# A mixture-of-experts block on TensorE: expert 2's weight loads issued in the shared part, and TensorE's opening of the expert part moved into its unit loop

### What does this kernel compute?

```python
# shared part: per batch entry, 64 of the 256 outputs come from one chosen expert matrix
h = gelu(einsum('bnd,hd->bnh', x, fc1_w) + fc1_b)                   # HID = 1024
shared = einsum('bnh,sh->bns', h, fc2_w) + fc2_b                    # 192 columns
expert_x = einsum('bnh,bph->bnp', h, experts_w[idx]) + experts_b[idx][:, None, :]
xt = concatenate([shared, expert_x], -1).reshape(2048, 256)
# expert part: E = 8, TOP_K = 2, F = 1024
G, I = top_k(sigmoid(xt @ Wg), 2)
h = gelu(einsum('nd,edf->enf', xt, W1) + b1[:, None, :])
y = einsum('enf,efd->end', h, W2) + b2[:, None, :]
combine = zeros((2048, 8)).at[arange(2048)[:, None], I].add(G)
out = x + einsum('ne,end->nd', combine, y)
```

### What was edited?

In the queue of SyncE the two raw loads of expert 2 stand behind the x loads of the last two shared tiles. The loop over experts that held them is peeled by one, and its first round has no raw load. In TensorE's program the opening becomes `start_up`, in the branch of the three-tile body, taken in a first round of an outer loop of two that has one unit with a word made by hand (three tiles). The 18 rounds of idle products ahead of the wait on `table_ready` are gone; 4 rounds stand ahead of that wait and 2 behind it, where 4 stood behind it, and 16 idle products instead of 24 follow the transposes.

```diff
-            with sp.Fori(6, NV) as v:
+            for v in range(6, NV):
                 load_x(v)
+                load_raw(2, v - 6)
...
             def during(e):
-                lo = sp.value_load(first_i[0:1, bass.ds(e, 1)], min_val=0, max_val=MAXU - 2)
+                lo = 0 if isinstance(e, int) else sp.value_load(first_i[0:1, bass.ds(e, 1)], min_val=0,
+                                                                max_val=MAXU - 2)
...
-                for m in range(2):
-                    load_raw(e + 2, m)
+                if not isinstance(e, int):
+                    for m in range(2):
+                        load_raw(e + 2, m)
...
-            with sp.Fori(0, E - 2) as e:
+            during(0)
+            with sp.Fori(1, E - 2) as e:
                 during(e)
...
             pe.wait_ge(gelu_done, C * NV)
-            keep_clock(18)
...
-            pe.wait_ge(table_ready, 1)
+            units_of = Units(pe, "pe_word", JW * T_AT)
+            rounds = pe.alloc_register("rounds")
+            pe.reg_mov(rounds, 1)
+
+            def start_up():
+
+
+                keep_clock(4)
+                pe.wait_ge(table_ready, 1)
+                pe.reg_mov(rounds, unit_count(pe) - 1)
+                units_of.fetch(0)
+                first_tiles = units_of.take().tiles
+                keep_clock(2)
+                pe.wait_ge(w_ready[0], 2)
+                turn_x(NV, JW)
+                idle_products(16)
+                for c in range(BACK):
+                    open_unit(0, c, 0, first_tiles)
+                    idle_products(8, 1)
+                pe.wait_ge(y_evac, NV)
+
+            with pe.Fori(0, 2) as real:
+                with pe.Fori(0, pe.snap(rounds, min_val=1, max_val=MAXU - 1)) as i:
+                    this = units_of.take()
+                    n_tiles, next_tiles, e, e_next = this.tiles, this.next_tiles, this.expert, this.next_expert
+                    with pe.If(n_tiles < 3):
+                        with pe.If(n_tiles > 1):
+                            expert_unit(i, e, e_next, next_tiles, 2)
+                        with pe.Else():
+                            expert_unit(i, e, e_next, next_tiles, 1)
+                    with pe.Else():
+                        with pe.If(real > 0):
+                            expert_unit(i, e, e_next, next_tiles, 3)
+                        with pe.Else():
+                            start_up()
+
             units = unit_count(pe)
-            units_of = Units(pe, "pe_word")
-            first_tiles = units_of.take().tiles
-            keep_clock(4)
-            pe.wait_ge(w_ready[0], 2)
-            turn_x(NV, JW)
-            idle_products(24)
-            for c in range(BACK):
-                open_unit(0, c, 0, first_tiles)
-                idle_products(8, 1)
-            pe.wait_ge(y_evac, NV)
-
-            with pe.Fori(0, units - 1) as i:
...
```

More of the change, by code:

```diff
@@ L226, in adaln_ffn, with __init__ @@
         class Units:
-            def __init__(self, eng, name):
+            def __init__(self, eng, name, word=None):
                 self.eng = eng
                 self.held = eng.alloc_register(name)
-                self.fetch(0)
+                if word is None:
+                    self.fetch(0)
+                else:
+                    eng.reg_mov(self.held, word)
             def fetch(self, i):
```

### Where does the old version spend its time?

How to read it: one execution, slowest core, us unless ns; L and a number is a source line. 1 busy time by engine, 2 the same in 40 slices (tenths; PEclk the granted TensorE clock), 3 DMA queues, 4 the chain that set the end, 5 groups by cost and what they waited for, 6 DMA issues and landing times.

```text
span 406.0 us, 11466 instructions
## 1 busy us (share of the span) xinstructions
PE 365.5 (90%) x2995; PEld 359.0 (88%) x2996; DVE 229.6 (57%) x630; ACT 244.2 (60%) x524; POOL 119.8 (29%) x108
## 2 busy tenths in 40 slices
PE   6999989999987687399999699999999999999970
PEld 5999989999987687399999599999999999999960
DVE  3363775555656446356677755557655545567530
ACT  3555656656641067367779766678766666777520
POOL 2070642233334200043050443113433112305251
PEclk9689999999999899599999999999999999999995
DMA  7992315221112675942467773225832223303042
GB/s 225 322 358 60 116 38 163 63 80 54 55 41 88 195 212 158 337 79 53 138 148 222 158 193 64 38 41 143 209 66 53 41 38 66 66 0 39 3 50 26
DMA packets 33353, 45.66 MB, mean 112 GB/s; under 512 B 2762, under 2 KB 29714, under 8 KB 33170
## 3 DMA queue, kind: packets, MB, share of 16 engines
q1 hardware_dynamic: 25072, 35.28, 27.3%
q0 software_dynamic: 7584, 9.85, 15.2%
q10 hardware_dynamic: 674, 0.24, 0.5%
HBM read 31.87 MB, written 15.59 MB: 117 GB/s over the span
## 4 chain that ended last, share of the span: by engine, by line
PE 75%; DMA 6%; DVE 5%; issue 4%; ACT 2%; SPq 2%; ACTq 2%; POOL 1%; POOLq 0%; DVEq 0%
PE hps L637 24%; PE yps L645 22%; PE yps L474 11%; PE hps L463 11%; PE xps L483 4%; DMA raw<-in_L_ffn_W 3%; DMA wg_sb<-in_L_ffn_Wg 2%; ACT g L874 1%; DMA expert_rows<-fill 1%; PE rL L529 1%; POOL out_rows L446 1%; PE yps L502 1%; SPq L323 1%; SPq L324 0%; DVE same L972 0%
## 5 line engine op out<-in xcount | busy, mean ns | idle before, releaser
L935 DVE TENSOR_TENSOR hT<-g,hT 128x256 fp32r<-128x256 f32 (+1 forms) x200 | 91.9, 463 | 105.8 <-ACT hT L877 69.6
L637 PE MATMUL hps<-xT,w1s 128*128 (+1 forms) x816 | 135.2, 301 | 14.6 <-issue 7.3
L637 PEld LDWEIGHTS hps<-xT,w1s 128*128 128x128 f32 x816 | 115.7, 191 | 18.0 <-issue 16.0
L645 PE MATMUL yps<-w2s,hT 128*128 (+1 forms) x888 | 128.2, 283 | 0.5 <-DVE hT L935 0.5
L430 POOL DMA_INDIRECT out_rows<-ysb,yidx x39 | 65.0, 1666 | 188.5 <-DVE ysb L1155 181.2
L645 PEld LDWEIGHTS yps<-w2s,hT 128*128 128x128 f32 x888 | 116.6, 190 | 0.7 <-DVE hT L935 0.7
L874 ACT ACTIVATE g<-hps,biasT 128x256 f32<-128x256 f32 (+1 forms) x136 | 68.5, 503 | 54.0 <-PE hps L637 48.6
L877 ACT ACTIVATE hT<-g 128x256 fp32r<-128x256 f32 (+1 forms) x136 | 61.1, 449 | 4.3
L474 PE MATMUL yps<-fc2T,hT 128*128 (+1 forms) x384 | 57.1, 290 | 1.3 <-DVE rows L958 1.3
L463 PE MATMUL hps<-xT,fc1T 128*128 128x256 f32 x384 | 58.1, 292 | 0.1
L463 PEld LDWEIGHTS hps<-xT,fc1T 128*128 128x128 f32 x384 | 52.2, 199 | 0.4 <-ACT g L777 0.4
(11 more groups left out here) (135 smaller groups left out, 249.5 us busy)
## 6 DMA issues: line engine op xcount, KB each, us to landing
raw<-in_L_ffn_W SPq DMA_DIRECT2D x16, 1024.0 KB, 5.0
xu<-expert_rows SPq DMA_DIRECT2D x17, 397.5 KB
expert_rows<-fill SPq DMA_DIRECT2D x8, 397.5 KB, 5.1
xu<-in_x SPq DMA_DIRECT2D x8, 256.0 KB
raw<-in_L_cond_fc_w SPq DMA_DIRECT2D x3, 512.0 KB, 7.0
b2bc<-in_L_ffn_b SPq DMA_DIRECT2D x1, 1024.0 KB, 11.7
out_rows<-ysb,yidx POOLq DMA_INDIRECT x39
raw<-in_L_cond_fc_w SPq DMA_DIRECT2D x2, 256.0 KB, 7.5
```

Of the source, the lines that this page charges most:

```text
L637: mm = nc.tensor.matmul(hps[:, c % 2, 0:n_rows], w1s[:, a, k, c * P:(c + 1) * P], xT[:, bass.ds(v % 2, 1), b, k, 0:n_rows], start=(n == 0) ...
L645: mm = nc.tensor.matmul(yps[:, j, 0:D], hT[:, a, c, j * P:(j + 1) * P], w2s[:, bass.ds(slot, 1), b, c, :], start=(c == 0 and n == 0), stop ...
L935: nc.vector.tensor_tensor(hT[:, 1, c, 0:n_rows], g[:, c, 0:n_rows], hT[:, 0, c, 0:n_rows].bitcast(F32), ALU.subtract).then_inc(hsplit_done, 1)
```

### How long did it take before?

| | before |
|---|---|
| time, median of 3 (lowest to highest) | 405.25 us (404.57 to 405.29) |
| the profiled execution: its time, its span | 407.69 us, 406.0 us |
| PE busy | 365.5 us (90%) |
| ACT busy | 244.2 us (60%) |
| DVE busy | 229.6 us (57%) |
| POOL busy | 119.8 us (29%) |
| mean granted TensorE clock | 0.954 |
| share of the chain that ended last: PE; DMA | 75%; 6% |
| one-tile, two-tile and three-tile second product on PE (L645), busy | 128.2 us, x888 |
| first product of the experts on PE (L637), busy; idle before it | 135.2 us, x816; 14.6 us |

### What did the forecast say?

The prediction took the late w2 load of expert 2, with ScalarE and then TensorE waiting, to bound the kernel where the change acts. 4.8 + 2.0 - 1.0 = 5.8 us took 405.25 to 399.4 us, range 396.6 to 402.8.

### Faster or slower?

Faster: a run takes 1.5% less time than it did.

The changed kernel takes 399.49 us (median of 6 runs, 397.40 to 400.64), the kernel before 405.27 us (median of 6, 404.57 to 407.69). The ratio is 0.9851, with a 95% interval of 0.9815 to 0.9887. Measured once more beside 13 runs of the kernel before, it was 0.9801 (0.9734 to 0.9868).

What follows compares the result with a forecast made beforehand.

Steps and rivals of the forecast that it cites:

- The wait of 4.81 us then goes: After unit 0, ScalarE's idle time for the late w2 load of expert 2 disappears with early loads, gaining 4.8 us.
- the last 1.09 us of "issue": At TensorE's restart after unit 0, the 1.09 us of issue at 168.30 us was expected to stay.
- no net gain there: TensorE's opening loses most idle products; its clock may recover later and the jump back may cost a fetch; no gain counted.
- The clock: From 169.39 to about 173.4 us, a shorter pause may let TensorE keep its clock, saving some 2 us.
- ScalarE's own splits: In unit 1, without the slow stretch ScalarE used to catch up, its splits should cost about 1 us.
- The strongest way to the other side: Opening at half clock, jump back waits for instructions: unit 0 some 6 us later, about 406.5 us; slower by over 0.2%: 0.07.

### Why was the prediction right in its time and wrong in its reason?

The time was forecast as 399.4 us (396.6 to 402.8), faster with a chance of 0.88. It is 399.49 us, with a ratio of 0.9851 (0.9815 to 0.9887).

**The main cause.** In the kernel before, TensorE stood still for 6.83 us after the first unit of the expert part, and two things held it side by side: a late load and missing code. ScalarE could not go on, since it waited 4.81 us for the late w2 load of expert 2; its last gelu that TensorE needed ended at 168.3 us. And TensorE had jumped back to the two-tile body, whose code had to be loaded first: a 16 KB packet of code starts at about 165.7 us and TensorE goes on at 169.39. Either alone is enough for most of the pause. With the early loads alone ScalarE's wait was gone, TensorE still paused 7.43 us, and the kernel took 408.39 us (ratio 1.0033, 0.9989 to 1.0077). With the new opening alone no code packet came between 137 and 370 us, ScalarE still waited 4.80 us, and the kernel took 405.27 us (0.9960, 0.9918 to 1.0001). Only together do they pay. The new place of the opening is one way to have the code there and not the only one: with the early loads, the old opening and fewer idle products the kernel took 400.68 us (0.9838, 0.9800 to 0.9877).

**"The wait of 4.81 us then goes" and is gained: this is the step that failed.** The wait did go, as forecast, but with the early loads alone nothing was gained (1.0033). The prediction took PE's pause (6.83 us) as a consequence of ScalarE's wait and put only the last 1.09 us of "issue" down to TensorE itself, saying that this would stay. In fact PE's idle row before said "issue" for the whole 6.83 us. That ScalarE ended at 168.3 and PE began at 169.39 shows only which of two waits ended last, by 1.09 us, and not that the other was short. The part that the prediction expected nothing of (the opening: "no net gain there") holds what the gain needed besides the early loads.

**What makes the code be there** is, by all that the runs show, its position. With the early loads and the opening in its old place, taking eight idle products out of the code ahead of the loop brought 401.34 us (0.9867, 0.9808 to 0.9927), and cutting the rounds of idle products while keeping those eight brought 408.84 us (1.0047, 1.0019 to 1.0075), with the pause of 8.49 us. The eight products are also about 1 us of work; that they act by this time and not by their place in the code is not excluded by a run, but the packets of code moved as if by the place. Nor is the place all: the changed kernel with 18 rounds of idle products put back fetched 18 packets in its one profiled execution, of 416.17 us, and with one round put back, whose code should be the same, 12; this stays open. Whether the new opening would do with all 24 products was not measured.

Why the position decides is argued, not shown: code comes in blocks of 16 KB, and whether the two-tile body lies in a block still held when TensorE jumps back should hang on where the block borders fall. No view of the trace shows addresses. The Trainium skill, "Runtime: NRT & Kernel Launch", section "Instruction fetch mechanics", says that code is refilled in 16 KiB blocks and that a taken branch to a page not held forces a fetch before the engine can go on. This case agrees with the first (12 packets carry 0.20 MB), and with the second as far as a trace can show it: two such packets lie in the pause of 7.43 us. The same section gives PE an instruction memory of 128 KiB, eight such blocks, and further on speaks of a window of two pages. The measurement goes with the larger figure: after its opening TensorE ran the loop over three bodies from 142 to 250 us without one packet, having fetched four blocks from 127 to 137 us.

**The clock: right.** The prediction gave 2.0 us for a clock that no longer falls. From the restart to the next unit's transposes it was 169.39 to 185.84 (16.45 us) and is 164.19 to 178.64 (14.45 us).

**ScalarE's own splits, expected to hold unit 1 back by 1.0 us: wrong.** PE waits for nothing in those 14.45 us.

**The opening, taken as no net gain: it costs some 2.4 us ahead of the first unit.** The last scatter ends at 135.35 us before and the rows of unit 0 are asked for 3.41 us later; after, it is 133.79 and 5.81 us. Of the eleven traces, the five with a code packet at 127 to 129 us have 5.1 to 5.8 us. Of the other six, where the next code packet comes at 136 us or later, five have 3.4 to 4.3 us, but one (eight products fewer) has 5.2. That the code packets are the cause is therefore not shown.

**The sum, for the two profiled executions** (406.0 and 396.9 us of span, 9.1 us apart): -6.06 us from the transposes of unit 0 to the restart (27.46 to 21.40), -2.00 for the clock behind it, +2.41 ahead of the transposes; together -5.65, beside -5.78 in the medians. The other 3.45 us lie outside the stretches that the change acts on: 1.55 us fell in the setup, where the clock of the kernel before was at 0.50 from 12 to 16 us and that of after was not, 1.54 us between 186 and 389 us, most of it a fall of the clock at 232 us in the kernel before alone, and 0.36 us in the tail. The predicted 5.8 us were 4.8 + 2.0 - 1.0; the measured ones are 6.06 + 2.00 - 2.41. The number was met because one term was too small, one had no counterpart and one was missing; that these made up for each other is luck.

**The strongest way to the other side** was a wait for code at the jump from the opening back to the loop's head, with unit 0 some 6 us late and a time of 406.5 us. No such pause came: from the opening to the restart after unit 0 TensorE never stood still for longer than 1.51 us, and that was for ScalarE. The wait for code stands at the jump forward into the opening. In the changed kernel these 10.36 us begin at 126.2 us and lie almost wholly beside VectorE's building of the table, ready at 135.5 us. With the 18 rounds of idle products put back ahead of it, the wait (9.37 us) began at 134.5 us, the transposes of unit 0 came 6.37 us later, and the kernel took 406.50 us (1.0016, 0.9980 to 1.0053). That this is the figure of the forecast is chance.

### What carries over to other kernels?

Where two engines stand still together, work out for each alone when it could have gone on; taking away one wait gains at most the distance to the other, and taking away ScalarE's alone gained nothing here. If a row says "issue" for several microseconds behind a jump in a program with large loop bodies, look at the instruction queue in that window, and move the load of the code to where the engine has nothing else to do. And treat a change of a few instructions ahead of such a loop as a change in time of its own: an unrelated edit can bring or take 7 us, so a part tested alone needs its code placed as in the whole.

### What did the runs show of the hardware that was not expected?

- Eight matmul instructions more or less ahead of a loop decided over a pause of 7 to 8 us after its first round: 401.34 against 408.39 us with the rounds full (ratios 0.9867 and 1.0033), 400.68 against 408.84 us with the rounds cut (0.9838 and 1.0047).
- At a jump forward over the code of a whole loop TensorE stood still for 10.36, 10.53, 10.37, 10.03 and 10.36 us in five traces of four kernels, and for 9.37 us where it came 8 us later. In this one case an emptier set of DMA engines (busy share 0.37 against 0.66) hardly shortened it. In the pauses of some 7 to 8 us after unit 0 it took 3.6 to 3.7 us from the first code packet to the next product: 165.7 to 169.4, 166.1 to 169.7 and 165.9 to 169.6 us in three kernels. The packet came only 3.1 to 4.8 us after the pause began.
- The clock can fall on a short pause. Behind the pauses of 7 to 8 us it was 0.50 each time, and six products took 1.64 or 1.65 us. But it had also fallen behind a pause of 1.65 us with the eight products fewer (six products 1.65 us), and not behind one of 1.51 us in the changed kernel (0.97 us).
